# A causal mask moved from a matrix product on TensorE into VectorE's row maximum, and one routed tile less

## The edit

The mask is kept in float32 with +1e12 at the forbidden places and is added on DVE. Queries are scaled by the negative factor, so that the bank holds the negative scores; DVE adds the mask, writes the sum back to the bank and takes the row minimum with the same instruction, one for each of the 4 sequences. That minimum is the negative maximum, and the exponential gets scale -1. The product on PE with the identity goes. The factor `PS` moves out of `a:eq` into the split of the transposed probabilities. In the tile stage the second tile of the last pair is left out: 64 full tiles' worth of rows over 16 experts fill at most 64 + 15 = 79 tiles.

```diff
+LIVE = NB * TOPK + NE - 1
-        idb = sb("idb", [P, P], BF16)
-        msk = sb("msk", [P, S], BF16)
+        msk = sb("msk", [P, S], F32)
+        def tiles(u):
+            return min(2, LIVE - 2 * u)
-                        sp.dma_start(idb[:, :], identb).then_inc(sem("mask_in"), 16)
                         sp.dma_start(msk[:, :], maskb).then_inc(sem("mask_in"), 16)
-                for i, r in enumerate((both & 511, both >> 9)):
+                for i, r in enumerate((both & 511, both >> 9)[:tiles(u)]):
-                mm(bank(SB_).rearrange("p (j k) -> p j k", j=GB), idb[:, :],
-                   msk[:, :].unsqueeze(1).broadcast_to([P, GB, S]), start=True, stop=False,
-                   skip_group_check=True)
                 for j in range(GB):
                     c = slice(j * S, (j + 1) * S)
                     last = three(bank(SB_)[:, c], qkT[:, 0, 0, c], qkT[:, 0, 1, c],
-                                 qkT[:, 1, 0, c], qkT[:, 1, 1, c], False, j == GB - 1)
+                                 qkT[:, 1, 0, c], qkT[:, 1, 1, c], True, j == GB - 1)
-            pe.wait_ge(sem("mask_in"), 32)
-                for i in range(2):        # turn_tile, gate_up, turn_m, down_tile, send
+                for i in range(tiles(u)):
-                A(qkT[:, w, 0, :], bank(QKV[b]), ACT.Copy, scale=QK_SCALE).then_inc(
+                A(qkT[:, w, 0, :], bank(QKV[b]), ACT.Copy, scale=(-QK_SCALE, QK_SCALE)[w]).then_inc(
-                A(pT[:, 0].rearrange("p j k -> p (j k)"), bank(TB), ACT.Copy).then_inc(sem("pT_hi"), 1)
+                A(pT[:, 0].rearrange("p j k -> p (j k)"), bank(TB), ACT.Copy, scale=PS).then_inc(sem("pT_hi"), 1)
-                             bias=nm4[:, j:j + 1], accum_out=es4[:, j:j + 1])
+                             bias=nm4[:, j:j + 1], scale=-1.0, accum_out=es4[:, j:j + 1])
-                pool.wait_ge(sem("p_r"), 2 * it + 2)
-                TT(pr, pr, eq4.unsqueeze(2).broadcast_to([P, GB, S]), ALU.mult).then_inc(sem("p_n"), 1)
+                pool.wait_ge(sem("p_r"), it + 1)
+                TT(pr, pr, er4.unsqueeze(2).broadcast_to([P, GB, S]), ALU.mult).then_inc(sem("p_n"), 1)
-                TT(pT[:, 1].rearrange("p j k -> p (j k)"), bank(TB), pT[:, 0].rearrange("p j k -> p (j k)"),
-                   ALU.subtract).then_inc(sem("pT_lo"), 1)
+                STT(pT[:, 1].rearrange("p j k -> p (j k)"), bank(TB), PS, pT[:, 0].rearrange("p j k -> p (j k)"),
+                    ALU.mult, ALU.subtract).then_inc(sem("pT_lo"), 1)
-                V.tensor_reduce(nm4, bank(SB_).rearrange("p (j k) -> p j k", j=GB), AX.X, ALU.max,
-                                negate=True).then_inc(sem("m_neg"), 1)
+                if g == 0 and h == 0:
+                    dve.wait_ge(sem("mask_in"), 16)
+                for j in range(GB):
+                    c = slice(j * S, (j + 1) * S)
+                    last = V.tensor_tensor_reduce(bank(SB_)[:, c], bank(SB_)[:, c], msk[:, :], 1.0, -MASKED, ALU.add, ALU.min,
+                                                  nm4[:, j:j + 1])
+                last.then_inc(sem("m_neg"), 1)
-                dve.wait_ge(sem("p_r"), 2 * it + 1)
-                V.tensor_scalar(eq4, er4, PS, None, ALU.mult).then_inc(sem("p_r"), 1)
```

More of the change, by code:

```diff
@@ L126, with build @@
 }
-def build(nc, x, yT, wa, wall, cst, ident, identb, maskb, pad, xg, y4, zb, x1d, x2t, out):
+def build(nc, x, yT, wa, wall, cst, ident, maskb, pad, xg, y4, zb, x1d, x2t, out):
     assert (WRES - NH * HW) % SMALL == 0 and sum(CUTS) == NH
@@ L645, in _ @@
             for b in range(2):
-                sp.wait_ge(sem(f"y_put{b}"), 32 * (PAIRS // 2))
+                sp.wait_ge(sem(f"y_put{b}"), 16 * sum(tiles(u) for u in range(b, PAIRS, 2)))
             out_d = out.rearrange("b s d -> s b d")
@@ L1091, in gate_up @@
                 pe.wait_ge(sem("me_v"), u + (CH + 2))
-                for i in range(2):
+                for i in range(tiles(u)):
                     tt = slice(i * P, (i + 1) * P)
@@ L1133, in _ @@
                 if u + 2 < PAIRS:
-                    turn_tile(u + 2, (u + 2) % 4, 32 * ((u + 2) // 4 + 1))
+                    turn_tile(u + 2, (u + 2) % 4, 32 * ((u + 2) // 4) + 16 * tiles(u + 2))
                 if u % 2:
@@ L1799, in lo_q @@
                 dve.wait_ge(sem(("q_hi", "k_hi")[w]), it + 1)
-                STT(qkT[:, w, 1, :], bank(QKV[b]), QK_SCALE, qkT[:, w, 0, :], ALU.mult,
+                STT(qkT[:, w, 1, :], bank(QKV[b]), (-QK_SCALE, QK_SCALE)[w], qkT[:, w, 0, :], ALU.mult,
                     ALU.subtract).then_inc(sem(("q_lo", "k_lo")[w]), 1)
@@ L2168, in _ @@
                     take(u + 2, u % 2)
-                    select(u + 2, (u + 2) % 4, 32 * ((u + 2) // 4 + 1))
+                    select(u + 2, (u + 2) % 4, 32 * ((u + 2) // 4) + 16 * tiles(u + 2))
                 lo_tile(u, u % 2)
@@ L2202 @@
     import numpy as np
-    import ml_dtypes
     import concourse.bacc as bacc
@@ L2261 @@
     c[MAIN:, C_SEG + 1] = 1
-    mask = np.where(np.tril(np.ones((S, S), bool)), 0.0, MASKED)
+    mask = np.where(np.tril(np.ones((S, S), bool)), 0.0, -MASKED)
     pad = np.zeros((1 + SPARE, P, RW // 2), np.float32)
@@ L2281 @@
         "in_wa": np.ascontiguousarray(wa), "in_wall": wall, "in_cst": c,
-        "in_ident": ident, "in_identb": np.eye(P).astype(ml_dtypes.bfloat16),
-        "in_maskb": mask.astype(ml_dtypes.bfloat16),
+        "in_ident": ident,
+        "in_maskb": mask.astype(np.float32),
         "in_pad": pad,
```

## The computation

```python
# cross attention (16 heads of 16), its result added to x through tanh(g_xattn)
x = x + tanh(g_xattn) * xattn(layernorm(x), ctx)
h0 = layernorm(x)
# self-attention: 16 heads, 128 wide, causal
scores = einsum('bqnd,bknd->bnqk', q, k) * scale
scores = where(tril(ones((s, s), bool)), scores, -1e9)
p = softmax(scores, axis=-1)
attn = einsum('bnqk,bknd->bqnd', p, v)
hid = h0 + attn @ o_w.T
# experts: each token goes to 4 of 16; shared expert beside them
top_w, top_i = top_k(softmax(rmsnorm(hid) @ gate_w.T), 4)
routed = sum over the 4 of weight * (silu(g) * u) @ w2
x = x + tanh(g_ffn) * (hid + routed + shared)
```

## Baseline

| | us |
|---|---|
| Median of 3 executions | 993.75 (993.18 to 994.84) |
| The profiled execution | 991.21 |
| Its span, first to last instruction | 989.3 |
| PE busy | 865.2 |
| DVE busy | 784.0 |
| ACT busy | 662.3 |
| POOL busy | 513.7 |

### One profiled run, no edit

One profiled execution on the slowest core, in us unless ns is written; L12 is line 12 of the kernel. 1 busy time (PEld: TensorE's weight loads), 2 busy tenths in 40 slices (PEclk: granted clock), 3 DMA queues, 4 the chain that ended last, 5 costly groups with the idle time before them and its releaser, 6 DMA issues. The chain is left out here.

```text
span 989.3 us, 23819 instructions
## 1 busy us (share of the span) xinstructions
PE 865.2 (87%) x8200; PEld 616.3 (62%) x8200; DVE 784.0 (79%) x1925; ACT 662.3 (67%) x1611; POOL 513.7 (52%) x608
## 2 busy tenths in 40 slices
PE   3466689999999998999999899998999589999970
PEld 1233356777777676676767677676765357777750
DVE  5788978878788888989998776778867777777738
ACT  3678868888887777778788676666653136666640
POOL 5688873556456364777745264210542615555550
PEclk8576569999999999999999999999999889999996
DMA  5322410101000010122000123014131534444439
GB/s 180 97 78 73 144 62 23 30 23 49 20 13 27 23 51 8 56 83 71 25 15 10 64 91 123 35 27 140 55 129 43 192 107 150 153 155 143 142 131 358
DMA packets 47827, 84.08 MB, mean 85 GB/s; under 512 B 6448, under 2 KB 36528, under 8 KB 47664
## 3 DMA queue, kind: packets, MB, share of 16 engines
q1 hardware_dynamic: 39792, 61.60, 19.7%
q0 software_dynamic: 6912, 19.93, 5.7%
q10 hardware_dynamic: 1008, 1.03, 0.3%
HBM read 52.92 MB, written 31.98 MB: 86 GB/s over the span
## 5 line engine op out<-in xcount | busy, mean ns | idle before, releaser
L665 PE MATMUL ps<-whi,ar 128*128 128x256 f16 (+1 forms) x800 | 226.6, 283 | 18.8 <-DVE ar L1765 9.5
L667 PE MATMUL ps<-whi,ar 128*128 128x256 f16 (+1 forms) x800 | 226.3, 283 | 0.0
L666 PE MATMUL ps<-wlo,ar 128*128 128x256 f16 (+1 forms) x800 | 226.2, 283 | 0.0
L1544 POOL TENSOR_TENSOR ar<-ar,sm 128x512 f32<-128x512 f32 x64 | 69.8, 1091 | 157.8 <-DVE sm L1831 157.8
L1459 POOL TENSOR_TENSOR sm<-sm,mhalf 128x1 f32<-128x1 f32 (+2 forms) x72 | 125.4, 1741 | 6.0
L665 PE MATMUL ps<-ar 128*128 128x128 f16 (+1 forms) x768 | 117.7, 207 | 8.9 <-DVE ar L1715 4.4
L1595 POOL DMA_INDIRECT y<-ar,idx x80 | 76.9, 962 | 90.8 <-ACT ar L1429 76.4
L666 PE MATMUL ps<-ar 128*128 128x128 f16 (+1 forms) x768 | 117.5, 206 | 0.0
L667 PE MATMUL ps<-ar 128*128 128x128 f16 (+1 forms) x768 | 117.5, 206 | 0.0
L665 PE MATMUL ps<-ar,whi 128*128 128x512 f16 x292 | 112.3, 385 | 0.1
L667 PE MATMUL ps<-ar,wlo 128*128 128x512 f16 x292 | 112.0, 383 | 0.0
(11 more groups left out here) (236 smaller groups left out, 2277.6 us busy)
## 6 DMA issues: line engine op xcount, KB each, us to landing
ar<-xg SPq DMA_DIRECT2D x80, 144.0 KB
ar<-in_wall SPq DMA_DIRECT2D x16, 512.0 KB, 3.7
stg<-in_wall SPq DMA_DIRECT2D x32, 188.0 KB, 2.5
ar<-in_wall SPq DMA_DIRECT2D x8, 608.0 KB, 4.5
whi<-y SPq DMA_DIRECT2D x4, 1024.0 KB, 8.8
wlo<-y SPq DMA_DIRECT2D x4, 1024.0 KB, 17.5
xg<-in_pad SPq DMA_DIRECT2D x1, 2304.0 KB
xg<-x1d SPq DMA_DIRECT2D x4, 512.0 KB, 4.2
```

Of the source, the lines that this page charges most:

```text
L665: mm(o, l_hi, r_hi, start=start, stop=False, skip_group_check=True)
L666: mm(o, l_hi, r_lo, start=False, stop=False, skip_group_check=True)
L667: return mm(o, l_lo, r_hi, start=False, stop=stop, skip_group_check=True)
L1544: TT(pr, pr, eq4.unsqueeze(2).broadcast_to([P, GB, S]), ALU.mult).then_inc(sem("p_n"), 1)
```

## Expected

PE paces each cross-attention period until the third head's maximum, then DVE; PE paces late heads. Cross-attention +1.4, late -4.4, tile -1.5, clock +0.5 sum to -4.0 us: 989.8 us, range 980.5 to 1002.

## On the chip

The kernel now needs 0.76% less time.

The changed kernel takes 987.14 us (median of 5 runs, 984.22 to 990.91), the kernel before beside it 994.84 us (5 runs, 993.18 to 996.66). The ratio is 0.9924, 95% interval [0.9904, 0.9944]: 5.6 to 9.6 us faster. The forecast was 989.8 us, 4.0 us under the kernel before; the change measured is 7.6 us, nearly twice that. A second measurement of the same kernel gave 988.23 us, ratio 0.9923 [0.9894, 0.9953].

What follows compares the result with a forecast made beforehand.

Steps and rivals of the forecast that it cites:

- Price of the maximum: p, DVE time per instruction of the four replacing the reduce: 0.28 us taken, 0.20 to 0.48 possible; +0.53 us per head.
- its maximum lies fully on the path to `c_lo.2`: Beside cross attention, the fourth head's dearer maximum on DVE delays the period's end by its full +0.53 us.
- the fourth mask gives nothing: Beside cross attention, removing the fourth head's PE mask product saves 0, since DVE sets the period's end.
- +0.26 for the key row: Second head's dearer maximum exceeds DVE's 0.27 us idle time, delaying key row and query product: +0.26 us per period.
- +0.14 us per period: Net for each period of four heads beside cross attention; +1.4 us for ten.
- the prediction's terms: Per cross-attention period: three masks -0.65, second head's maximum +0.26, third head 0, fourth head's maximum +0.53 us.
- the same term: In router periods, the fourth head's maximum lies on the path to `a:lo_k.3`, ahead of the score product: +0.53 us.
- The prediction's limit for a loss, p = 0.32: Rival: DVE becomes the bound in its dense stretch; slower from this price on, up to +20 us; chance 0.26.
- DVE has 1.6 us to spare per head: Six late periods without cross attention: dearer maximum costs nothing, masks give -5.2 us, less 0.74 at one router wait: -4.4.
- The clock: PE's longer wait before the score product at 383.00 may drop the following matmuls to 1.2 GHz: +0.5 us.
- The tile: Dropping the 80th tile ends the POOL scatter chain 1.26 us sooner and saves 0.2 us of transposes: -1.5 us.
- DVE was not on the path: Sign that the forecast is wrong: periods beside cross attention fall to 38.2 us, instead of staying at 38.7 to 39.1.

Runs made afterwards that it cites:

- 9: Changed kernel with DVE's cut of the previous head's values moved ahead of the maximum for each period's second and third head; 992.97 us, ratio 0.9999 to the kernel before.
- edit 6: Changed kernel with the four masked minima replaced by one 512-column addition and one 512-column minimum; 996.87 us, ratio 1.0032 to the kernel before.
- 5: Changed kernel with one unused extra 512-column DVE reduce ahead of each head's maximum; 1005.52 us, ratio 1.0109 to the kernel before.
- experiment 3: Kernel before with the mask product left out and nothing in its place, DVE work unchanged; 987.2 us, ratio 0.992.
- experiment 4: Changed kernel with 80 tiles and a same-size PE product over zeros kept ahead of the scores; 992.94 us, ratio 0.9978 to the kernel before.
- experiment 2: Kernel before with only the leftover tile dropped (79 tiles), its own mask product and maximum kept; 994.65 us, ratio 0.9998.
- 10: Changed kernel with the router's 4.9 us softmax step on DVE cut in two, second half at the period's end; 982.2 us, ratio 0.9882 to the kernel before.
- edit 8: Changed kernel with PE's gate/up product of the shared expert's last chunk ahead of an earlier chunk's down product; 986.07 us, ratio 0.9918 to the kernel before.

## Looking back

### Why the prediction was right, point by point

The forecast, 2 to 10 us faster, holds, and the median lies 2.7 us under the predicted time. But the parts are not those that it added up: the one for the periods beside cross attention had the wrong sign, and that the total stayed in the range is in part luck.

- **Price of the maximum.** p = 0.28 was forecast, 0.25 measured; the middle value was the right choice, and the second output is an instruction that overlaps. The Trainium skill, "VectorE: DVE Perf Modes", section "The TRN2 errata — SBUF-src ops pay a fixed extra latency per instruction", by which the price was estimated at 0.258 us, lies near this 0.25, in part by luck: its figure is for one instruction, and the like of it without a second output (L1703) starts the next 0.20 us later and is shown with 0.294. The advice of the Trainium skill in the same section, tiles of 512 or more so that the fixed cost is paid once, does not carry over to this edit: two large instructions took 1.33 us and four small fused ones 0.94, and the fused form needs one pass over the scores instead of two.
- **The step that failed: "its maximum lies fully on the path to `c_lo.2`", and "the fourth mask gives nothing".** From this and the +0.26 for the key row came +0.14 us per period. Measured: -0.77, with all four masks given back but 0.1. With the measured p the prediction's terms would give -0.65 + 0.14 - 0.11 + 0.41 = -0.21, so the price is not the reason. DVE before, behind the fourth maximum (started at 251.57):

```profile
252.94 0.30 DVE L1709 TENSOR_REDUCE ps<-ps 128x64 f32<-128x128 f32 x1
253.15 0.68 DVE L1800 SCALAR_TENSOR_TENSOR ar<-ps,ar 128x512 f16<-128x512 f32 x1
254.05 0.22 DVE L1715 TENSOR_TENSOR ar<-ps,ar 128x64 f16<-128x64 f32 x1 [0.22 <-ACT ar L1219]
```

ACT before, the instruction that ends the wait of L1715 and the one ahead of it:

```profile
253.21 0.69 ACT L1206 ACTIVATE ar<-ps,sm 128x512 f32<-128x512 f32 x1
253.78 0.23 ACT L1219 ACTIVATE ar<-ps 128x64 f16<-128x64 f32 x1
```

`c_lo.2` (L1715) waited for ACT's `c_hi.2` (L1219), which stood behind L1206 in a row of ACT instructions without a gap from 252.24 on. Its input, DVE's `c_add` (L1709), was done at 253.24, 0.5 us before it started. In DVE's own order `a:lo_q.3` (L1800) stands between the two; such an instruction is followed after 0.6 us (251.57 behind 250.97), so L1715 could have started at 253.75 and had 0.3 us to spare. Another 0.2 us lie between the end of the maximum (251.57 + 0.59) and L1698, which waited for PE until 252.36. That is 0.5 us, and the dearer maximum needs 0.35. The dense DVE timeline was read as a critical one. In the kernel after, L1799 starts at 255.82, so by the same distance L1714 could have started at 256.42. ACT's `c_hi.2` ended at 256.54 (256.30 + 0.24), so ACT still ends the wait and 0.1 us is left. The wait at `1:cat` is as before, DVE and PE:

```profile
256.57 0.23 DVE L1714 TENSOR_TENSOR ar<-ps,ar 128x64 f16<-128x64 f32 x1
```

```profile
256.20 0.38 PE L670 MATMUL ps<-ar,wlo 128*128 128x512 f16 x1
256.94 0.61 PE L716 MATMUL ps<-idn,ar 128*128 128x128 f16 x8 [0.35 <-DVE ar L1714]
```

The key row (L1648) costs nothing either: PE's waits after do not name it, and it appears only when another edit delays it further (9, 6 and 5). In router periods the same term was to lengthen PE's wait ahead of the score product; the three waits are 1.57, 1.57 and 2.17 us before and after. Experiments 3 and 4 show the two halves apart: 38.16 us without the product and with the old maximum, 38.93 with a product and the new one.
- **But the slack was nearly used up.** 0.6 us more per head costs 1.04 us per steady period, 0.4 more (edit 6) costs 0.49. The prediction's limit for a loss, p = 0.32, fits the result of edit 6, but by luck. In its trace head 0 to head 63 is 3.1 us longer than before, all of it from behind the tenth period, at the cut of the values, where the prediction had no loss.
- **Late periods.** "DVE has 1.6 us to spare per head" took idle time for slack. The maximum's extra stands directly ahead of `a:lo_v`, which PE waits for: -2.3 us from the eleventh period on, where -4.4 was forecast. The clock has to be the same for this: the traces before and after both run at 1.2 GHz for a stretch at 678 us, and those of experiments 2 and 3 don't. Without the DVE cost, experiment 3 against 2, it is -3.9, so the dearer maximum costs some 1.6 us there, which the prediction put at nothing; with the product kept (experiment 4, with a fall there too) it costs 2.0. A late head that was to fall from 7.21 to 7.0 us takes 7.17, and 6.99 in experiment 3.
- **The clock.** +0.5 us was put down for one stretch that might fall to 1.2 GHz (half of 1.3 would be 0.65), because its wait would grow by 0.7 us. The wait ahead of the score product did not grow (the one at the transposes behind it did, from 0.29 to 0.51), and the stretch fell all the same, and another with it. PE in the kernel after, behind a wait ahead of the score product and another at the transposes:

```profile
384.16 0.61 PE L716 MATMUL ps<-idn,ar 128*128 128x128 f16 x8 [0.51 <-DVE ar L1714]
...
384.87 0.63 PE L669 MATMUL ps<-ar,whi 128*128 128x512 f16 x1
385.30 0.63 PE L670 MATMUL ps<-ar,wlo 128*128 128x512 f16 x1
```

Starts 0.43 us apart instead of 0.215, 1.2 GHz instead of 2.4: six such matmuls cost 1.3 us. The same comes back at 497 us, behind a wait for `2:max.3`:

```profile
496.55 0.26 PE L756 MATMUL ps<-idn,mx 128*104 128x128 f16 x1 [1.93 <-DVE mx L1682]
...
498.63 0.63 PE L669 MATMUL ps<-ar,whi 128*128 128x512 f16 x1
```

Before, the same wait was 1.80 us and the matmul behind it took 0.38:

```profile
496.76 0.26 PE L753 MATMUL ps<-idn,mx 128*104 128x128 f16 x1 [1.80 <-DVE mx L1683]
...
498.45 0.38 PE L666 MATMUL ps<-ar,whi 128*128 128x512 f16 x1
```

But the length of the wait doesn't decide it. In the trace of experiment 2, with the attention code of the kernel before, the same 1.80 us are followed by a fall:

```profile
501.65 0.26 PE L758 MATMUL ps<-idn,mx 128*104 128x128 f16 x1 [1.80 <-DVE mx L1688]
...
504.05 0.63 PE L670 MATMUL ps<-ar,whi 128*128 128x512 f16 x1
```

In experiments 3 and 10 the same place has a wait of 1.93 us and stays at 2.4 GHz. The attention stage has three such falls in each of the two traces with the old attention code, three in those of experiments 3 and 4, and four or five in the five traces with the code of the changed kernel. So the change seems to cost one or two of them, at 0.3 to 1.6 us each. Compared at equal falls, the first ten periods are 6.5 us shorter than in the trace of experiment 2, which fell in the same three, and not the 4.4 that the trace of the kernel before gives.
- **The tile: -1.5 us was forecast, -0.2 measured, between -1.5 and +1.1.** The step that named the chain of scatters and loads was right about it and missed the other path, 0.28 us shorter.
- **Sum.** Ten periods with cross attention -4.4 instead of +1.4 (the clock is in these), and the late ones -2.3 instead of -4.4, make -6.7 in the traces. The times give -5.8 for the mask change alone and -7.6 for both; the 1.8 us between them would fit the tile's 1.5, experiment 2 alone speaks for less, and the intervals leave both open. The errors of the first term and of the others went opposite ways. The 2.7 us that the prediction gives for a p of 0.258 are 2.6 by its own terms, 12 x 0.022 for ten periods.

By its own criteria the prediction had said: periods of 38.2 us show that "DVE was not on the path". They are 38.15. PE's wait at the transposes was to grow to 1 us; it stayed at 0.35. What stays open: why the kernel with the product kept is 1.7 us faster than before in the timed runs, whether the tile is worth anything, whether the third product earlier (edit 8) is, what starts and ends a fall of the clock, and where the last 0.09 us of the four products go in a steady period.

### What to carry to other kernels

A dense timeline is not a critical path: ask of each wait at its end which release came last, and how long the other inputs had been ready; here that look at ACT, and at DVE's own instructions behind the maximum, shows 0.5 us of slack. Idle time of an engine is not slack either if its order puts the longer instruction directly ahead of one that another engine waits for. And before a gain at the end of a chain is counted, look for the next path: the wait that it removes may be 0.28 us long. Late, the mask's 0.2 us of PE time were lost again in an order on DVE. And cutting one 4.9 us block in that order gave some 4 us, about half of what the whole change gave; its trace has four fewer falls of the clock, so count those before a gain is put down to the waits.

### What the hardware showed unexpectedly

- A DVE instruction with a second output is shown as two (320 and 139 ns), and four in a row start 0.25 us apart, so the second output costs some 0.05 us beside L1703's 0.20.
- The same code with the same waits falls to half clock at different places in different executions: behind a wait of 1.80 us at 497 us not in the trace of the kernel before, but in that of experiment 2. One fall made a period 0.3 to 1.6 us longer.
- Before the first head the mean granted clock (0 to 147 us) ranged from 0.59 (the kernel after) to 0.84 (experiment 6), and the first exponential came at 149.85 to 155.27 us; the latest has the highest clock, so the clock doesn't explain it. Two single profiles are not to be compared by their spans.
